# Second layer: half of the weighted sum over experts goes to ScalarE and GpSimd

## The edit

The experts' sums are made on two sides. For experts 1, 3 and 5 VectorE gathers as before. For experts 0, 2 and 4 ScalarE reads s_ps_d, scales each tile by its weights and writes it to SBUF: expert 0 to a second accumulator acc2, experts 2 and 4 to a tile part. GpSimd adds part to acc2 (experts 2 and 4) and, after the gather of expert 3, VectorE's acc to acc2. VectorE's gather of expert 5 takes acc2 in place of acc. The down product of an odd expert waits for ScalarE in place of VectorE. Both tiles lie in a constant that is not needed any more.

```diff
--- before.py
+++ after.py
@@ -1225,7 +1225,8 @@
         N = GROUP * P
         C = HEADS // 2
         STEPS = NS + E1
-        SUMS = GROUP * (E1 + 1)
+        SUMS = GROUP * (E1 // 2 + 1)
+        PARTS = GROUP * (E1 // 2)
         EPS = 1e-6
         SCALE = 1.0 / math.sqrt(HD)
         SET_DVE, SET_POOL = 14, 13
@@ -1249,6 +1250,8 @@
         gh = sb("s_gh", [P, 2, N])
         h2 = sb("s_h2", [P, 2, N])
         acc = sb("s_acc", [P, 2, GROUP, P])
+        spare = field(core, "proj").rearrange("p (a t n) -> p a t n", a=2, n=P)
+        acc2, part = spare[:, 0], spare[:, 1]
         down = sb("s_down", [P, STEPS - 1, P])
         msq = sb("s_msq", [P, GROUP])
         rms = sb("s_rms", [P, GROUP])
@@ -1294,6 +1297,7 @@
         c_made, c_read = sem("s_c_made"), sem("s_c_read")
         up_made, h_ready, gate_made, th_ready = sem("s_up_made"), sem("s_h_ready"), sem("s_gate_made"), sem("s_th_ready")
         h2_ready, down_made, acc_step = sem("s_h2_ready"), sem("s_down_made"), sem("s_acc_step")
+        part_ready, joined = sem("s_part_ready"), sem("s_joined")
         gh_ready = sem("s_gh_ready")
         route, tanh_in, tanh_out, w_ready = sem("s_route"), sem("s_tanh_in"), sem("s_tanh_out"), sem("s_w_ready")
         z_made, msq_ready, rms_own, rms_ready = sem("s_z_made"), sem("s_msq_ready"), sem("s_rms_own"), sem("s_rms_ready")
@@ -1436,6 +1440,9 @@
                         fetch(far, (2, 3))
                 if nxt and nxt.cyc == 0 and k == 0:
                     add_rows(nxt)
+                r, x = behind(k, 2, prev, run)
+                if r and x - NS in (2, 3, 4):
+                    join(r, x - NS)
                 if k == 5 and nxt:
                     halve(nxt)
                 if k == 2 and nxt and nxt.cyc == 0:
@@ -1458,6 +1465,16 @@
                                        field(core, "pb").unsqueeze(1).broadcast_to([P, GROUP, P]),
                                        ALU.add).then_inc(res_ready, 1)
 
+            def join(r, e):
+
+                if e == 3:
+                    pool.wait_ge(acc_step, SUMS * r.b + 12 + BASE)
+                else:
+                    pool.wait_ge(part_ready, PARTS * r.b + 4 * (e // 2) + 4 + BASE)
+                pool.wait_ge(joined, 3 * r.b + {2: 0, 3: 1, 4: 2}[e] + BASE)
+                pool.tensor_tensor(acc2[:, :, :], acc2[:, :, :], acc[:, r.side] if e == 3 else part[:, :, :],
+                                   ALU.add).then_inc(joined, 1)
+
             over_runs(pool, head, slot)
 
         @block.sync
@@ -1563,11 +1580,16 @@
                                           ALU.add).then_inc(acc_step, 1)
                     return
                 e = x - NS
+                if e % 2 == 0:
+                    return
                 dve.wait_ge(down_made, 8 * r.b + x + 1 + BASE)
                 dve.wait_ge(w_ready, 3 * r.b + 3 + BASE)
+                if e == E1 - 1:
+                    dve.wait_ge(joined, 3 * r.b + 3 + BASE)
                 for t in range(GROUP):
-                    dve.wait_ge(acc_step, SUMS * r.b + 4 * e + 1 + t + BASE)
-                    dve.scalar_tensor_tensor(acc[:, r.side, t, :], ps_d[:, tiles(t)], w[:, r.side, t, e:e + 1], acc[:, r.side, t, :],
+                    dve.wait_ge(acc_step, SUMS * r.b + 4 * (e // 2) + 1 + t + BASE)
+                    dve.scalar_tensor_tensor(acc[:, r.side, t, :], ps_d[:, tiles(t)], w[:, r.side, t, e:e + 1],
+                                             acc2[:, t, :] if e == E1 - 1 else acc[:, r.side, t, :],
                                              ALU.mult, ALU.add).then_inc(acc_step, 1)
 
             def rms_norm(r):
@@ -1729,6 +1751,18 @@
                 turn(r)
                 top_tanh(r)
 
+            def scaled(r, e):
+
+                act.wait_ge(down_made, 8 * r.b + NS + e + 1 + BASE)
+                act.wait_ge(w_ready, 3 * r.b + 3 + BASE)
+                if e == 0:
+                    act.wait_ge(acc_step, SUMS * r.b + BASE)
+                if e == 4:
+                    act.wait_ge(joined, 3 * r.b + 1 + BASE)
+                for t in range(GROUP):
+                    act.activation((part if e else acc2)[:, t, :], ps_d[:, tiles(t)], ACT.Copy,
+                                   scale=w[:, r.side, t, e:e + 1]).then_inc(part_ready, 1)
+
             def top_tanh(r):
                 act.wait_ge(tanh_in, r.b + 1 + BASE)
                 act.activation(top[:, :], top[:, :], ACT.Tanh, scale=0.5).then_inc(tanh_out, 1)
@@ -1737,6 +1771,9 @@
                 if run:
                     tanh(run, k)
                     up(run, k)
+                r, x = behind(k, 2, prev, run)
+                if r and x >= NS and (x - NS) % 2 == 0:
+                    scaled(r, x - NS)
                 if k == 1 and prev:
                     move(prev, AT, att[:, :, :].rearrange("p t n -> p (t n)"), ps_n[:, 0:256])
                 if run:
@@ -1898,7 +1935,11 @@
 
             def down_step(r, x):
                 pe.wait_ge(h2_ready, 8 * r.b + x + 1 + BASE)
-                pe.wait_ge(acc_step, SUMS * r.b + (4 * (x - NS) + 4 if x >= NS else 0) + BASE)
+                e = x - NS
+                if e < 0 or e % 2 == 0:
+                    pe.wait_ge(acc_step, SUMS * r.b + (4 * (e // 2) + 4 if e >= 0 else 0) + BASE)
+                else:
+                    pe.wait_ge(part_ready, PARTS * r.b + 4 * (e // 2) + 4 + BASE)
                 for t in range(GROUP):
 
                     last = pe.matmul(ps_d[:, tiles(t)], h2[:, x % 2, tiles(t)],
```

## What the kernel has to compute

```python
sel = top 2 of 6 experts by gate + gate_bias
weights = softmax(where(sel, gate, -inf))                      # [n, 6]
h = xf @ exp_Wup[e] + exp_bup[e]
h = silu(h @ exp_Wg[e] + exp_bg[e]) * h
eo = h @ exp_Wdown[e] + exp_bdown[e]                           # all 6 experts, densely
combined = einsum('ne,enh->nh', weights, eo)                   # the sum that the change touches
z = combined + share_out                                       # 2 shared experts
y = residual + z
xf = y * rsqrt(mean(y * y) + EPS) * norm_w[j]
```

## Where the time went without the edit

| | |
|---|---|
| time, median of 3 (lowest to highest) | 2367.09 us (2365.11 to 2368.47) |
| the profiled execution: its time, its span | 2366.44 us, 2364.5 us |
| granted TensorE clock, mean | 0.987 |
| busy over the span: PE, DVE, ACT, POOL | 86%, 82%, 51%, 28% |
| busy from 1100 to 2364 us: PE, DVE, ACT, POOL | 1144.31, 1149.74, 713.47, 250.71 us of 1264 |
| the chain that ended last, by engine | PE 21%, DVE 21%, issue 9%, ACT 2% |
| its largest lines | DVE s_acc L1570 5%, PE s_ps_d L1904 5% |

### Profiler output for the unedited kernel

The page is one execution under the profiler, slowest core; times in us unless marked ns, Lnnn a source line. Parts: engine busy times, 40 slices in busy tenths (PEclk is TensorE's granted clock), DMA queues, the critical chain, the costliest instruction groups (busy, mean ns, idle before and its releaser), DMA issues.

```text
span 2364.5 us, 48601 instructions
## 1 busy us (share of the span) xinstructions
PE 2033.5 (86%) x13758; PEld 1522.2 (64%) x13758; DVE 1946.7 (82%) x4846; ACT 1215.9 (51%) x1950; POOL 668.3 (28%) x1019
## 2 busy tenths in 40 slices
PE   6117999999999997787998988989989889899897
PEld 6104666666666664665777777767767777777776
DVE  5776888888888885346999998998999989999997
ACT  3003555655556555333554655555556555556564
POOL 3012454455544555004031121130311211202110
PEclk9999999999999999898999999999999999999999
DMA  6000111110111100560000000000000000000000
GB/s 242 0 0 25 29 29 30 29 29 27 29 29 30 29 27 19 145 162 10 1 14 8 6 10 7 6 15 2 12 9 5 11 7 6 15 2 12 8 1 10
DMA packets 74098, 64.18 MB, mean 27 GB/s; under 512 B 8208, under 2 KB 70544, under 8 KB 73648
## 3 DMA queue, kind: packets, MB, share of 16 engines
q1 hardware_dynamic: 69744, 53.35, 7.9%
q0 software_dynamic: 4160, 8.53, 1.1%
HBM read 24.49 MB, written 20.58 MB: 19 GB/s over the span
## 4 chain that ended last, share of the span: by engine, by line
PE 21%; DVE 21%; issue 9%; ACT 2%; DVEq 1%; POOL 0%; ACTq 0%; POOLq 0%
DVE s_acc L1570 5%; PE s_ps_d L1904 5%; DVE s_gh L1549 3%; DVE s_fmax L1585 3%; PE s_ps_c L134 3%; PE s_ps_c L136 2%; PE s_ps_c L1822 2%; PE s_ps_c L135 2%; DVE s_cur L1638 1%; PE s_ps_u L134 1%; DVE s_feat L1587 1%; PE s_ps_d L1913 1%; PE s_ps_u L136 1%; PE s_ps_u L135 1%; ACT s_feat L1708 1%
## 5 line engine op out<-in xcount | busy, mean ns | idle before, releaser
L767 DVE TENSOR_REDUCE a_mx<-a_ps_a 128x2 f32<-128x512 f32 x512 | 334.7, 684 | 74.3 <-PE a_ps_a L925 72.2
L1697 ACT ACTIVATE s_h<-s_ps_u,pack 128x512 f32<-128x512 f32 x256 | 176.0, 687 | 279.5 <-PE s_ps_u L136 279.5
L1904 PEld LDWEIGHTS s_ps_d<-s_down,s_h 128*128 128x128 f32 x2048 | 263.2, 191 | 83.4 <-DVE s_acc L1570 57.4
L1904 PE MATMUL s_ps_d<-s_down,s_h 128*128 128x128 f32 x2048 | 277.0, 278 | 38.9 <-DVE s_acc L1570 38.9
L861 ACT ACTIVATE a_ex<-a_ps_s 128x1024 f32<-128x1024 f32 x256 | 261.4, 1022 | 8.9 <-PE a_ps_s L946 8.5
L1702 ACT ACTIVATE s_th<-s_ps_g,s_half_b 128x512 f32<-128x512 f32 x256 | 174.7, 683 | 170.6 <-PE s_ps_g L136 170.1
L925 PE MATMUL a_ps_a<-a_kz,a_qs 128*128 128x512 f32 x512 | 222.5, 466 | 35.5 <-ACT a_full L855 16.7
L1570 DVE SCALAR_TENSOR_TENSOR s_acc<-s_ps_d,s_w,s_acc 128x128 f32<-128x128 f32 x768 | 215.0, 342 | 0.7 <-PE s_ps_d L1904 0.7
L946 PE MATMUL a_ps_s<-a_qm,a_kz 128*128 128x256 f32 x1024 | 209.4, 326 | 0.0
L1549 DVE SCALAR_TENSOR_TENSOR s_gh<-s_ps_g,s_gate_b,s_h 128x512 f32<-128x512 f32 x256 | 190.4, 744 | 11.9 <-issue 11.6
L646 POOL CAST a_upper<-a_full 128x256 fp32r<-128x256 f32 x256 | 114.9, 449 | 297.8 <-ACT a_full L855 213.6
(11 more groups left out here) (339 smaller groups left out, 4585.8 us busy)
## 6 DMA issues: line engine op xcount, KB each, us to landing
a_kz<-a_ks SPq DMA_DIRECT2D x256, 64.0 KB, 2.0
slots_in<-n_zero SPq DMA_DIRECT2D x8, 736.0 KB, 19.3
e_xs<-slots_in SPq DMA_DIRECT2D x23, 256.0 KB, 2.9
e_w<-pack_dram SPq DMA_DIRECT2D x46, 128.0 KB, 2.3
slots_out<-e_y SPq DMA_DIRECT2D x23, 256.0 KB, 2.5
x<-x_dram SPq DMA_DIRECT2D x8, 512.0 KB, 4.3
out_dram<-s_res SPq DMA_DIRECT2D x16, 256.0 KB, 2.3
pack<-pack_dram SPq DMA_DIRECT2D x1, 2656.0 KB, 13.8
```

Of the source, the lines that this page charges most:

```text
L767: dve.tensor_reduce(mx[:, r.par, t, 4 * g + 2 * jp:4 * g + 2 * jp + 2], ps_a[place % 2][:, :].rearrange("p (h k) -> p h k", h=2), AX.X, AL ...
L1697: act.activation(h[:, x % 2], ps_u[:, :], ACT.Identity, bias=step(x)[1]).then_inc(h_ready, 1)
L1904: last = pe.matmul(ps_d[:, tiles(t)], h2[:, x % 2, tiles(t)], down[:, step(x)[4], :], start=(x == 0 and t == 0) or x >= NS, stop=x >= NS, ...
```

## On the chip

Change in run time: +1.8%.

The changed kernel takes 2408.83 us (2407.47 to 2413.47, 4 runs) beside 2367.77 us for the kernel before in the same comparison: the ratio is 1.0179 (95% interval 1.0161 to 1.0197), 41 us or 1.3 us for each of the 32 runs.

The account below looks back on a forecast made before the run. In the second layer VectorE and TensorE are both busy 91%, so what counts is which gather ends a wait. 35 - 7 - 13 = plus 15 us gave 2382 us, between 2345 and 2404 us.

Parts of the forecast that it names:

- Little of the removed work lies on the path: Second layer: three gathers leaving VectorE, half of 215.0 us, save only 0.3 to 0.5 us a run, 10 to 16 us.
- the addition of the first layer's rows: GpSimd's addition of these rows moves out of the router's way: minus 7 us.
- The twelve scaled copies fit into ScalarE's idle time: Twelve added ScalarE copies per run, about 0.3 us each, fit into ScalarE's idle time.
- The addition for expert 2 holds up the router: plus 35 us: GpSimd's addition starts amid the router's small operations, ahead of expert 3's gather: plus 1.1 us a run, 35 us.
- The addition for expert 3 is offset by the gather of expert 4 that is gone: GpSimd's addition hits the next small VectorE operations, but the removed gather of expert 4 offsets this.
- The sum: Router delay 35 us, less 7 for the rows' addition and 13 for removed gathers: plus 15 us.
- The strongest way to the other side: VectorE's small operations slip between GpSimd's additions, only the savings remain: 2345 us; chance of a faster kernel 0.27.

## Review

### Why the prediction had the direction and missed the size

The main cause of the loss: GpSimd's additions, each about 1.3 us long, fall on VectorE operations that read SBUF and hold them up until they end, in the stretch where TensorE waits for VectorE. Without the additions, the rest of the change left in, the kernel took 2369.54 us in place of 2408.83; with all of them, but placed where VectorE reads PSUM, it took 2372.89 us (1.0009 of the kernel before, 0.9999 to 1.0019); added to the kernel before with nothing else changed they made it 2439.32 us.

- *Little of the removed work lies on the path.* Right in kind, but the credit was sized too high. I had credited 13 us for the gathers and 7 us for the addition of the first layer's rows, which gets out of the router's way. With none of the new additions the ratio is 1.0007 (0.9998 to 1.0017), so there was no net gain: VectorE was busy 81.7 us less and idle instead, 53 us of it in longer waits for TensorE's feature products. TensorE's waits for gathers had been for those of experts 1 and 3 (12.9 and 25.0 of 38.9 us), which stayed. In that kernel the rows' addition met the router more often (5.7 us more on its first operation), which may hide a gain of that size, but not one of 13 us. In the changed kernel the rows' addition did leave the router (its first operation is back at 0.18 us every time, 7.4 us less), but it landed on silu's second product, and the product of the rows on the last operation behind the router.
- *The twelve scaled copies fit into ScalarE's idle time.* Right: they took 380 ns each, somewhat more than the 0.3 us forecast, and with no additions TensorE waited for them once, for 0.9 us.
- *The addition for expert 2 holds up the router: plus 35 us.* Right in kind and place. It began 0.66 us after the router's first operation, forecast 0.7. The held operation took 0.94 us in place of 0.18, so 0.76 us a run and not 1.1: a reduction and an operation that had begun just ahead went through first. Leaving this one addition out made the kernel 23 us faster (2385.51 us), 25 us when each is taken beside the kernel before that ran with it.
- *The addition for expert 3 is offset by the gather of expert 4 that is gone*, so its cost was put at nothing. This is the step that failed. With the addition for expert 2 left out, the kernel was still 16 us slower than before (ratio 1.0067, 1.0050 to 1.0084). Two small operations are held up behind the router, from 183 and 179 ns to 1070 and 864 ns on average, not one: GpSimd's next work, which used to run early, waits in order behind the addition and starts as it ends. That is 28.3 and 21.9 us of stretch, 1.6 us a run, against one gather of 1.12 us; and TensorE had not been waiting for the gather that is gone. TensorE's wait for feature products, which stand behind these operations, rose from 19.8 to 32.9 us.
- *The sum.* Forecast 35 - 7 - 13 = 15 us; measured 41 us, that is 25 us for the addition in the router and 16 us for all the rest, with no net credit. TensorE's waits for VectorE grew by 21.8 us and its busy time by 21.3 us. Of the latter, up to 13.6 us go with a lower granted clock, a term that the sum lacked. What the rest of TensorE's longer busy time is, about 8 us, was not settled.
- *The strongest way to the other side*, that the small operations slip between GpSimd's additions, didn't come about: in the changed kernel the held operation of the router has a median of 936 ns over 32 times.

### What to carry to other kernels

Before work goes to GpSimd, look at what VectorE does in the very microseconds in which it will run: in these traces operations that read PSUM, and reductions, went on beside it, while products, sums and comparisons of SBUF operands stood until it ended, however small they were. A wait put into an engine's order also moves all that stands behind it, so look where that lands: here the held work did as much harm as the addition. And a busier engine made lighter brings nothing unless its removed work ends a wait of another: 81.7 us off VectorE brought no net gain here.

### What the runs showed of the hardware

- An operation of 128x24 (0.18 us alone) took 0.94 to 1.14 us beside an addition of GpSimd in one run of the changed kernel; one with a single SBUF input (the multiplication by 0.5 that makes the experts' weights) was held up too, to 1.01 us, but a reciprocal of 128x32 was not (0.35 us inside an addition). The Trainium skill, "SBUF — State Buffer", section "Who interferes with whom", lists that multiplication's kind, tensor_scalar, among the operations that can enter a mode which uses both ports, and so can contend with GpSimd; the trace agrees, 1.01 us in place of 0.18.
- It goes the other way too. Where silu's product had waited for one addition of GpSimd (1.40 us in place of 0.69, at 1910.74 us in the changed kernel), the next addition, which began while that product still ran, took 1.75 us in place of 1.3.
- Short stalls of TensorE in a row can lower its clock. In the kernel with GpSimd's other work moved into the router (2455.97 us) TensorE was idle for 2.69 and then 0.80 us, and the windows of 1 us from 1948 to 1952 us show a granted clock of 0.72, 0.50, 0.50 and 0.57: it was at the 1.2 GHz level. In the changed kernel it fell ten times before the end, seven of them after two idle stretches of about 0.8 us each; but after stretches of 1.40 and 1.87 us (at 1930.7 and 1934.6 us) it didn't fall. In windows of 1 us after 1110 us, 17 were below 0.95 in the kernel before, 51 in the changed one, and 133 in the kernel with the longest stalls; 8 of each are at the very end. A delay on another engine is thus paid once as TensorE's idle time, and in part again as slower matmuls.
- What a lower clock costs depends on the stage. In the profiled execution of the kernel with the additions under PSUM reads, 1 minus the granted clock sums to 54.6 us ahead of 1060 us (11.9 us in the kernel before), and its second layer began only 3.2 us later. In the second layer, where TensorE is busy 91% of the time, 47.6 us more of it went with 49.6 us more of TensorE's busy time. So the mean granted clock of a whole execution (0.967 and 0.987 for these two kernels) doesn't tell which is slower.
